# Last layer: the last group's token parts in dead weight columns, its results in all eight banks, twelve biases by matmul

### Which function is being tuned?

```python
def _L3_cond_ref(x, y, weight, mask, bias):
    masked_w = weight * mask[None, :, :]
    w_bot = jnp.einsum('bg,got->bot', y, masked_w)     # one 256 x 256 matrix for each batch
    return jnp.einsum('bnt,bot->bno', x, w_bot) + bias
...
x = x + _L3_cond_ref(x, cond_8, L3_cond_weight, L3_cond_mask, L3_cond_bias)
```

### What was edited?

The token parts of tiles 12 to 15 (the last group) no longer go to the two slots of `xg`, but to columns of `parts` whose last use is over once blocks 0 to 7 of the last group's weights are built. ScalarE writes their high parts at pairs 20, 22, 24 and 26; GpSimd writes the low parts of tile 12, VectorE those of 13 to 15 at pairs 23, 25 and 27. The bias comes by matmul from pair 20 on, not from pair 24. Pairs 24 to 31 take banks 0 to 7 in turn, not banks 4 to 7 twice.

```diff
@@ -1875,7 +1875,11 @@
 
 
     xg, acc, bias3_b, bias3_hl, pick, pick32 = (mem[k] for k in ("xg", "acc", "bias3_b", "bias3_hl", "pick", "pick32"))
-    ps_b, ps_o = banks[0:4], banks[4:8]
+    ps_b = banks[0:4]
+
+    def bank_of(pair):
+
+        return banks[pair % 8 if pair >= before_last else 4 + pair % 4]
 
     s_xhi = sem("s_xhi_3")
     s_xlo0 = sem("s_xlo0_3")
@@ -1892,7 +1896,9 @@
     s_pick = sem("s_pick")
     s_out = sem("s_out")
     before_last = (NG - 1) * GB // 2
-    last_tiles = (NG - 1) * GB // BLK + 1
+    first_by_matmul = before_last - GB // 4
+    last_tiles = (NG - 1) * GB // BLK
+    hi_at = {before_last - 4 + 2 * n: last_tiles + n for n in range(GB // BLK)}
 
     def pair_of(g, p):
 
@@ -1904,19 +1910,29 @@
             ms = range(2 * p + 2, min(2 * p + 4, NBK))
         return 8 * g + p, 4 * g + p // 2, ms
 
-    xs = xg[:, :, :, :].rearrange("p u c t -> p u (c t)").rearrange(
-        "p u (k b h t) -> p u k b h t", k=KD, b=BLK, h=2)
-
-    def tile_lo(eng, tile, u, done):
+    tile_cols = 2 * KD * BT
+    late_parts = mem["parts"][:, 0:2 * tile_cols * (GB // BLK)].bitcast(F32R)
+
+    def stacked(tile):
+
+        if tile < last_tiles:
+            flat = xg[:, tile % 2, :, :].rearrange("p c t -> p (c t)")
+        else:
+            n = tile - last_tiles
+            flat = late_parts[:, n * tile_cols:(n + 1) * tile_cols]
+        return flat.rearrange("p (k b h t) -> p k b h t", k=KD, b=BLK, h=2)
+
+    def tile_lo(eng, tile, done):
 
         eng.wait_ge(s_xhi, tile + 1)
+        xs = stacked(tile)
         for k in range(KD):
-            m = eng.tensor_tensor(xs[:, u, k, :, 1, :], acc[:, ds(tile * BLK, BLK), k, :],
-                                  xs[:, u, k, :, 0, :].bitcast(F32), ALU.subtract)
+            m = eng.tensor_tensor(xs[:, k, :, 1, :], acc[:, ds(tile * BLK, BLK), k, :],
+                                  xs[:, k, :, 0, :].bitcast(F32), ALU.subtract)
         m.then_inc(done, 1)
 
     def by_matmul(pair):
-        return pair >= before_last
+        return pair >= first_by_matmul
 
     def bias_rows(rows):
         return bias3_b[rows, :].unsqueeze(1).broadcast_to([TOK, 2, D])
@@ -1938,7 +1954,8 @@
             for g in range(NG):
                 for p in range(GB // 2):
                     pair, tile, ms = pair_of(g, p)
-                    q, u = p % 4, tile % 2
+                    q, xs = p % 2, stacked(tile)
+                    ps_o = bank_of(pair)
                     if p == 0:
                         if g > 0:
                             for m in ms:
@@ -1948,27 +1965,30 @@
                         wait(pe, s_blo, NBK * g)
                     if p % 2 == 0:
 
-                        if 0 < tile < last_tiles:
+                        if 0 < tile <= last_tiles:
                             pe.wait_ge(s_xlo, tile)
                         else:
-                            pe.wait_ge(s_xlo0, max(tile - last_tiles + 2, 1))
-                    wait(pe, s_o, pair - 3)
+                            pe.wait_ge(s_xlo0, max(tile - last_tiles + 1, 1))
+                    if pair < before_last:
+                        wait(pe, s_o, pair - 3)
+                    elif pair >= before_last + 4:
+                        pe.wait_ge(s_o, pair - 7)
                     if by_matmul(pair):
-                        if pair == before_last:
+                        if pair == first_by_matmul:
                             pe.wait_ge(s_b3lo, 1)
                             pe.wait_ge(s_pick, 4)
-                        mm(ps_o[q][:, :].rearrange("p (b o) -> p b o", b=2), pick[:, :],
+                        mm(ps_o[:, :].rearrange("p (b o) -> p b o", b=2), pick[:, :],
                            bias3_hl[:, :].unsqueeze(1).broadcast_to([P, 2, D]), start=True, stop=False,
                            skip_group_check=True)
                     for b in range(2):
-                        at = (q % 2) * 2 + b
+                        at = q * 2 + b
                         w = [wbot(mem, g)[:, 2 * p + b, h, :] for h in range(2)]
                         if ms:
                             pe.wait_ge(s_blo, g * NBK + ms[b] - 3)
                         for k in range(KD):
-                            x = xs[:, u, k, at, :, :].rearrange("p h t -> p (h t)")
+                            x = xs[:, k, at, :, :].rearrange("p h t -> p (h t)")
                             for h in (1, 0):
-                                m = mm(ps_o[q][:, b * D:(b + 1) * D], x, w[h][:, k * D:(k + 1) * D],
+                                m = mm(ps_o[:, b * D:(b + 1) * D], x, w[h][:, k * D:(k + 1) * D],
                                        start=k == 0 and h == 1 and not by_matmul(pair),
                                        stop=k == KD - 1 and h == 0, skip_group_check=True)
                             if b == 1 and k == KD - 1:
@@ -1981,23 +2001,27 @@
 
         @block.scalar
         def _(se):
-            def tile_hi(tile, u):
-                wait(se, s_p, 2 * tile - 2)
+            def tile_hi(tile):
+                if tile < last_tiles:
+                    wait(se, s_p, 2 * tile - 2)
+                else:
+                    se.wait_ge(s_b, (NG - 2) * NBK + 2 * (tile - last_tiles) + 2)
+                xs = stacked(tile)
                 for k in range(KD):
-                    m = se.activation(xs[:, u, k, :, 0, :], acc[:, ds(tile * BLK, BLK), k, :], ACT.Copy)
+                    m = se.activation(xs[:, k, :, 0, :], acc[:, ds(tile * BLK, BLK), k, :], ACT.Copy)
                 m.then_inc(s_xhi, 1)
 
             def upper_out(pair):
 
                 se.wait_ge(s_p, pair + 1)
-                se.activation(staged(pair), ps_o[pair % 4][TOK:, :].rearrange("p (b o) -> p b o", b=2),
+                se.activation(staged(pair), bank_of(pair)[TOK:, :].rearrange("p (b o) -> p b o", b=2),
                               ACT.Copy).then_inc(s_upper, 1)
 
             def hi(g, m, e):
                 se.wait_ge(s_b, (g - 1) * NBK + m + 1)
                 se.activation(mixed(mem, g, m, 0), built(ps_b[e]), ACT.Copy).then_inc(s_bhi, 1)
 
-            tile_hi(0, 0)
+            tile_hi(0)
 
             for g in range(NG):
                 for p in range(GB // 2):
@@ -2009,8 +2033,10 @@
                         se.activation(bias3_hl[:, :], bias3_b[:, :], ACT.Copy).then_inc(s_b3hi, 1)
                     for m in ms:
                         hi(g + 1, m, m % 4)
-                    if p % 2 == 0 and tile + 1 < NB // BLK:
-                        tile_hi(tile + 1, (tile + 1) % 2)
+                    if p % 2 == 0 and tile + 1 < last_tiles:
+                        tile_hi(tile + 1)
+                    if pair in hi_at:
+                        tile_hi(hi_at[pair])
                     if pair > 0:
                         upper_out(pair - 1)
             upper_out(NB // 2 - 1)
@@ -2034,15 +2060,17 @@
             pool.tensor_copy(pick[:, :], pick32[:, :]).then_inc(s_pick, 1)
             pool.wait_ge(s_pick, 4)
             pool.wait_ge(s_bias3, 16)
-            done = 0
+            done = tiles = 0
             for pair in range(NB // 2 + 1):
-                tile = pair // 2 + 1
-                if pair % 2 == 0 and tile < last_tiles:
-                    wait(pool, s_biased, done)
-                    tile_lo(pool, tile, tile % 2, s_xlo)
+                for tile in (pair // 2 + 1, last_tiles):
+                    if pair % 2 == 0 and (tile < last_tiles or pair == before_last - 4) and tile == tiles + 1:
+                        wait(pool, s_biased, done)
+                        tile_lo(pool, tile, s_xlo)
+                        tiles += 1
                 if pair > 1 and not by_matmul(pair - 2):
-                    add_bias(pair - 2, min(tile, last_tiles - 1), done)
+                    add_bias(pair - 2, tiles, done)
                     done += 1
+            assert tiles == last_tiles
 
         @block.vector
         def _(dve):
@@ -2054,10 +2082,10 @@
             def sum_out(pair):
 
                 dve.wait_ge(s_upper, pair + 1)
-                nc.vector.tensor_tensor(staged(pair), ps_o[pair % 4][0:TOK, :].rearrange("p (b o) -> p b o", b=2),
+                nc.vector.tensor_tensor(staged(pair), bank_of(pair)[0:TOK, :].rearrange("p (b o) -> p b o", b=2),
                                         staged(pair), ALU.add).then_inc(s_o, 1)
 
-            tile_lo(nc.vector, 0, 0, s_xlo0)
+            tile_lo(nc.vector, 0, s_xlo0)
             for g in range(NG):
                 for p in range(GB // 2):
                     pair, _, ms = pair_of(g, p)
@@ -2067,9 +2095,8 @@
                         dve.wait_ge(s_b3hi, 1)
                         nc.vector.tensor_tensor(bias3_hl[TOK:, :], bias3_b[TOK:, :],
                                                 bias3_hl[TOK:, :].bitcast(F32), ALU.subtract).then_inc(s_b3lo, 1)
-                    tile = pair // 2 + 1
-                    if pair % 2 == 0 and last_tiles <= tile < NB // BLK:
```

(3 more changed lines are left out.)

### What did one profiled run look like?

One profiled execution on the slowest core, in us unless ns is written; L12 is line 12 of the kernel. 1 busy time (PEld: TensorE's weight loads), 2 busy tenths in 40 slices (PEclk: granted clock), 3 DMA queues, 4 the chain that ended last, 5 costly groups with the idle time before them and its releaser, 6 DMA issues. The chain is left out here.

```text
span 1207.0 us, 26640 instructions
## 1 busy us (share of the span) xinstructions
PE 1168.4 (97%) x7948; PEld 1031.8 (85%) x7948; DVE 928.4 (77%) x1398; ACT 742.8 (62%) x1266; POOL 488.9 (41%) x749
## 2 busy tenths in 40 slices
PE   7889999999999999999999999999998999999897
PEld 7777888888888888888888888899998999999796
DVE  7966677766767767787877787777776899999577
ACT  4355555555555556666666666666666777777486
POOL 5541132132223224343444333323223577776475
PEclk9899999999999999999999999999998999999899
DMA  5132444444345444445444544566682555553023
GB/s 148 70 117 103 155 149 164 166 172 141 139 168 173 160 152 158 168 158 181 163 166 159 179 162 169 185 204 217 210 241 85 184 183 182 182 180 108 15 55 79
DMA packets 57151, 185.60 MB, mean 154 GB/s; under 512 B 6368, under 2 KB 29152, under 8 KB 57056
## 3 DMA queue, kind: packets, MB, share of 16 engines
q1 hardware_dynamic: 57056, 184.45, 45.6%
HBM read 177.09 MB, written 7.34 MB: 153 GB/s over the span
## 5 line engine op out<-in xcount | busy, mean ns | idle before, releaser
L762 PE MATMUL bank<-xg,whl 128*128 128x256 f32 (+1 forms) x736 | 222.8, 303 | 0.0
L763 PE MATMUL bank<-xg,whl 128*128 128x256 f32 (+1 forms) x736 | 221.0, 300 | 0.0
L764 PE MATMUL bank<-xg,whl 128*128 128x256 f32 (+1 forms) x736 | 221.0, 300 | 0.0
L762 PE MATMUL bank<-ahl,whl 128*128 128x256 f32 (+1 forms) x608 | 207.5, 341 | 10.7 <-DVE ahl L531 8.0
L1011 POOL TENSOR_TENSOR acc<-acc,y 128x128 f32 x160 | 104.2, 651 | 257.6 <-DVE y L1372 192.0
L764 PE MATMUL bank<-ahl,whl 128*128 128x256 f32 (+1 forms) x608 | 202.3, 333 | 0.0
L763 PE MATMUL bank<-ahl,whl 128*128 128x256 f32 (+1 forms) x608 | 201.8, 332 | 0.0
L1205 ACT ACTIVATE ahl<-bank 128x512 fp32r<-128x512 f32 x136 | 81.4, 599 | 153.7 <-DVE bank L1310 153.7
L1310 DVE TENSOR_TENSOR bank<-bank,gel 128x512 f32<-128x512 f32 x136 | 94.5, 695 | 64.8 <-ACT gel L1199 41.9
L764 PEld LDWEIGHTS bank<-xg,whl 128*128 128x128 f32 x736 | 138.8, 189 | 6.0
L763 PEld LDWEIGHTS bank<-xg,whl 128*128 128x128 f32 x736 | 138.7, 188 | 5.3
(11 more groups left out here) (213 smaller groups left out, 2747.9 us busy)
## 6 DMA issues: line engine op xcount, KB each, us to landing
raw<-in_w SPq DMA_DIRECT2D x208, 768.0 KB, 4.6
acc<-in_x SPq DMA_DIRECT2D x8, 512.0 KB, 3.8
parts<-w_parts SPq DMA_DIRECT2D x16, 256.0 KB, 5.9
out<-acc SPq DMA_DIRECT2D x32, 128.0 KB, 2.4
stage<-in_weight SPq DMA_DIRECT2D x16, 128.0 KB, 3.9
stage<-in_mask SPq DMA_DIRECT2D x16, 128.0 KB, 4.3
w_parts<-stage SPq DMA_DIRECT2D x32, 64.0 KB, 3.7
w_parts<-last SPq DMA_DIRECT2D x16, 64.0 KB, 3.9
```

The lines of the kernel that those rows point to most:

```text
L762: mm(out, w_lo, x_hi, start=start, stop=False, **kw)
L763: mm(out, w_hi, x_lo, start=False, stop=False, **kw)
L764: return mm(out, w_hi, x_hi, start=False, stop=stop, **kw)
```

### What were the times without the change?

| | |
|---|---|
| Time, median of 3 | 1211.13 us |
| Time of the profiled execution | 1208.82 us |
| Its span | 1207.0 us |
| TensorE busy over the span | 1168.4 us (97%) |
| VectorE, ScalarE, GpSimd busy | 928.4, 742.8, 488.9 us |

### What was expected?

TensorE's waits for token parts were taken to hold the last eight pairs. Gains of 1.0 us ahead of pair 24 and 1.6 us behind sum to 2.6, taken as 2.5: 1208.6 us, 8 times in 10 within 1207.9 to 1209.4.

### Faster or slower?

Run time stayed within half a per cent, down by 0.21%.

The changed kernel took 1208.14 us (median of 8 runs, 1206.25 to 1210.14), the kernel before 1211.21 us beside it (8 runs, 1208.88 to 1212.26). The ratio is 0.9979, 95% interval 0.9969 to 0.9989: about 2.5 us or 0.2% less, between 1.3 and 3.8 us (the two medians themselves lie 3.1 us apart). The forecast was 1208.6 us.

A forecast was written before the change was run, and what follows sets the result against it.

The forecast's parts named there:

- The sum: Last layer, pairs 24 to 31: 1.0 us gained ahead of pair 24 plus 1.6 us behind it, 2.6 us; 2.5 taken.
- The tail behind pair 31's first matmul: End of the last layer: one copy, one sum and one store behind the last matmul stay as they were.
- The late token parts of tile 12: Pair 24's 1.86 us wait is for GpSimd's low parts, ended 1191.42; written earlier, pair 24 starts near 1190.5, 1.0 us earlier.
- for want of a free slot: Tile 12: ScalarE could write the high token parts only late because no slot was free.
- VectorE beside GpSimd: Pairs behind 24: VectorE's first low parts take 2.74 us while GpSimd adds biases, against 0.74 us for the last.
- just in time: After pair 24's wait, VectorE's low token parts are made just in time; after the change, ahead of TensorE.
- The price of the bias matmuls: Pairs 20 to 23: those of 20 and 22 come ahead of pair 24, 0.46 us; those of 21 and 23 fall into waits.
- The eight banks: Pairs 24 to 31: eight banks take away the short wait on sums, within the 8.4 us for seven pairs, 1.6 less.
- The other side: Slower case: four bias matmuls (0.92 us) and ScalarE's token part delay the last weight part, later waits stay: 1211.3 us; slower 0.03.

### Why was the prediction right, and which step of it failed?

The main cause: in the last group (pairs 24 to 31, tiles 12 to 15) TensorE stood waiting for token parts, and the change makes them be ready in time, by order and by quieting GpSimd. From pair 20's first matmul to the end of the last sum, the kernel before took 23.87 us and the changed one 21.26. With the bias by matmul and eight banks, and the token parts in their old slots and old order, it took 22.74; with the early token parts and eight banks, and GpSimd adding the bias of pairs 20 to 23, 22.83. Neither half alone gives much over 1.1 of the 2.61 us.

The two halves don't simply add. In the kernel before, the chain that ended last did not run through TensorE's wait ahead of pair 24, but through VectorE, which went from sums to low token parts almost without a pause from 1190.51 us until it released pair 28 (pieces of that chain; `xg` are the low parts of tiles 13 and 14):

```profile
1191.91 2.66 DVE xg L1914 x2
...
1196.00 1.83 DVE xg L1914 x2
...
1197.87 0.50 PE bank L1960
```

So when pair 24 came 1.49 us earlier with GpSimd still adding the bias (9.65 us after pair 20, not 11.14), 0.46 us of that went into longer waits behind it, and the last sum came only 1.04 us earlier.

**The sum.** Forecast were 1.0 us ahead of pair 24 and 1.6 us from there to pair 31; measured were 1.02 and 1.58. The forecast of 1208.6 us stands against 1208.14, and the ratio's interval holds 2.6 us; that interval (1.3 to 3.8 us) is too wide to bear out a sum by itself, and the spans of the traces do it. The tail behind pair 31's first matmul was said to stay: 2.71 us before, 2.70 after.

**The late token parts of tile 12.** This is where a step failed. The prediction said that pair 24's wait of 1.86 us, marked "issue" (the profile shows no releaser), was for GpSimd's low parts, and that these were late because ScalarE had no free slot for the high parts. The first was right: the low parts ended at 1191.42, 0.10 us ahead of the matmul, and when the bias of pairs 20 to 23 came by matmul the same wait was put down to GpSimd by name (1.68 us). The second, "for want of a free slot", was wrong. ScalarE's program had the high parts behind the last two weight blocks, and it stood waiting for TensorE to build those, already in the kernel before, where pair 22's first matmul, behind the slot's last reader, started at 1185.70 us (ScalarE's timeline, the two blocks and the high parts):

```profile
1187.29 0.60 ACT L1998 ACTIVATE wodd<-bank 128x512 fp32r<-128x512 f32 x1 [0.46 <-PE bank L785]
1188.66 0.60 ACT L1998 ACTIVATE wodd<-bank 128x512 fp32r<-128x512 f32 x1 [0.77 <-PE bank L785]
1189.15 0.71 ACT L1987 ACTIVATE xg<-acc 128x256 fp32r<-128x256 f32 x2
```

With the bias by matmul and eight banks, and the parts in the old slots and old order, pair 22's first matmul started 5.54 us after pair 20's, and ScalarE wrote the high parts at 9.22 us. When they were only moved ahead of those two blocks, in the same slot, it wrote them at 6.81 us, pair 24 started 10.11 us after pair 20 (11.63 without that edit), and the last sum ended at 21.24 us: as in the changed kernel. The dead columns were not needed for this gain; they allow the order, but so did the slots. The number came out in spite of the wrong reason, because the change brings the new order along with the new place.

**VectorE beside GpSimd.** The prediction had VectorE's low parts slow because GpSimd added biases. That holds; they were not "just in time", as it put it, but late: pairs 26 and 28 waited 0.50 and 0.61 us for them (TensorE's timeline of the kernel before, then VectorE's at tile 14):

```profile
1194.63 0.50 PE L1960 MATMUL bank<-bias_hl,pick 128*128 128x512 f32 x1 [0.50 <-DVE xg L1914]
...
1197.87 0.50 PE L1960 MATMUL bank<-bias_hl,pick 128*128 128x512 f32 x1 [0.61 <-DVE xg L1914]
```

```profile
1195.93 1.89 DVE L1914 TENSOR_TENSOR xg<-acc,xg 128x256 fp32r<-128x256 f32 x2
```

VectorE's two instructions of a tile took 2.74, 1.89 and 0.74 us before, the last with GpSimd done; 0.76 each in the changed kernel; 1.86 and 2.34 us for the first two tiles when only GpSimd's bias of pairs 20 to 23 was put back, though the parts lay in the new place; and 0.74 to 0.77 in the old slots with GpSimd at rest. So it is GpSimd and not the place. The Trainium skill, "SBUF — State Buffer", section "Who interferes with whom", says that a VectorE instruction with two SBUF inputs contends with a GpSimd instruction that reads SBUF, and one with at most one SBUF input, outside the 2-port modes, does not. The traces agree on both: these instructions read two tensors in SBUF, the on-chip memory of the tokens (`acc` and the high parts), while VectorE's sums, with one input from a bank, took 0.67 to 0.69 us with GpSimd busy or not.

**The price of the bias matmuls.** The prediction put two of the four (0.46 us) on the path. Without any bias for pairs 20 to 23 the last sum ended at 20.80 us in place of 21.26: 0.46 us. Pair 20's delays the build of the weight blocks that ScalarE converts ahead of the next token parts (ScalarE began these 3.24 us later on the profile's clock, with 3.01 us of that already there at pair 20), and pair 22's comes ahead of the last block.

**The eight banks.** The prediction said that they take away a short wait on sums; with banks 4 to 7 used twice, and the rest of the change in place, the last sum ended 0.29 us later, so it is a small term, and it lay inside the 1.6 us.

**The other side.** The prediction saw a slower kernel if all four bias matmuls and ScalarE's earlier token part delayed the last low weight part to 1191.6 us, and the later waits stayed: 1211.3 us, though by its own terms pair 24 would then come 0.1 us later than before, and the time be 1211.2. The part ended at 1193.45 − 3.01 = 1190.44 on the old profile's clock, 0.46 us later than before: ScalarE's extra 0.71 us fell into times when it waited for TensorE.

### What carries over to other kernels?

An engine that works in program order can hold back a copy whose buffer has long been free: before finding it another buffer, see what stands ahead of it in its own program and what that waits for (here, with the old slots, moving a copy ahead of two waits made the last sum 1.50 us earlier). Taking an engine off work that ends no wait itself can pay, if that work slows another engine's instructions that the path does wait for: here four bias matmuls cost 0.47 us ahead of pair 24 and saved 2.04 us of waits behind it, 1.57 us net. Where an effect is smaller than the scatter of single executions, lay the traces over each other at an event ahead of the change.

### What was not expected of the hardware?

GpSimd did not pay for the contention in its own times. In the kernel before its bias additions began 1.45 to 1.46 us apart beside VectorE's token parts (1191.55, 1193.01, 1194.46, 1195.91), and 1.45 us apart without them (1180.46, 1181.91), while a mean instruction of VectorE's token parts took 932 ns, against 422 ns in the changed kernel (the groups of VectorE's instructions by line and shape, before and then after):

```profile
L1914 DVE TENSOR_TENSOR xg<-acc,xg 128x256 fp32r<-128x256 f32 x6 | 5.4, 932 | 0.0
```

```profile
L1930 DVE TENSOR_TENSOR parts<-acc,parts 128x256 fp32r<-128x256 f32 x6 | 2.3, 422 | 0.1
```
